# A DLRM tower on one core: one-hot compares against constants in PSUM, table splits through ScalarE's rounding, and a turn moved between lookup couples

## The chip, the cores and the metric

The kernel runs on one core of one Trainium2 chip. The metric is the device time of one execution in microseconds (us). The runs of the kernel before gave a median of 362.38 us (three runs, 361.42 to 363.37). Shorter is better.

## The reference, cut to what matters

```python
e = stack([tbl_f[ids[:, f]] for f in range(26)], axis=1)     # [2048, 26, 128], tables of 1000 to 125000 rows
T = concatenate([r_dense[:, None, :], e], axis=1)            # [2048, 27, 128]
Z = einsum('bnd,bmd->bnm', T, T)
z = Z[:, iu0, iu1]                                           # the 351 pairs above the diagonal
h = concatenate([z, r_dense], axis=1)
h = maximum(h @ W_top1 + b_top1, 0)                          # 479 -> 512
h = maximum(h @ W_top2 + b_top2, 0)                          # 512 -> 256
y = h @ W_top3                                               # 256 -> 1
```

## The kernel before, in words

The 2048 samples are 16 tiles of 128, taken two at a time: 8 units of 256 samples. For each unit all 27 vectors of a sample must stand transposed in the SBUF tile `T` (128 dimensions on the partitions). They come there in two ways.

**Gathers and turns.** Sixteen of the 26 embedding tables are read row by row: GpSimd issues one indirect DMA for each table and tile (line 425), TensorE transposes what landed (`turn`, line 767) in five rounds of three or four vectors for each tile, and ScalarE copies the result out of PSUM (`turn_out`, line 620).

**Lookups.** The ten smallest tables (1000 rows each) are held in SBUF as 8 chunks of 125 rows, and a lookup is a matmul with a one-hot matrix. DVE makes it (`compare`, line 464): for each chunk number c from 0 to 7 one TENSOR_SCALAR writes 1.0 where `ids_near`, the id less 8 times the partition's number, equals c. So one compare is eight instructions of 125 x 256, and its result is one of two buffers of `hot`. TensorE then runs 16 matmuls for a lookup (`look`, line 745): 8 chunks, each with a leading part `tab_hi` and a rest `tab_lo`, both stored in the rounded float32 format that TensorE reads fast. A table therefore has to be split first: DVE cuts the low 12 bits away (`lead`, lines 435 to 446), ScalarE copies that into `tab_hi` (`hi_out`, line 590), DVE subtracts it from the raw table into `tab_lo` in four instructions (`rest`, lines 448 to 458). Three tables (`WHOLE`: 1, 3, 5) are looked up raw in unit 0 and split during unit 0's work; the other seven are split one after another in the first 40 us, in three raw slots that are loaded anew by SP (`load_raw`, line 307) as they come free.

When `T` holds a tile, TensorE multiplies each sample's 27 vectors with themselves (`products`, line 776, 32 pairs of samples in four blocks that use the two PSUM banks of `gram_ps` in turn), DVE copies the result out (`gram_out`, line 490), SP writes it to HBM and reads it back as pairs on the partitions (`shuffle`), and two layers follow as matmuls (`layer1`, line 794, `layer2`, line 815).

**The order.** Every engine's program is written out by hand and runs in that order; semaphores tie them together. The loop of unit u on TensorE (lines 891 to 923) is: the products of tile (u, 0), then a first half with the rest of the turns of tile (u, 1), lookup couples 0 to 2 of unit u + 1 and layer 1 of unit u - 1; the products of tile (u, 1); and a second half with the turns of tile (u + 1, 0) and lookup groups 3 to 5. In the first half, from unit 1 on, couples 0 and 1 stand behind each other and the turn of round 2 follows them; the turn of round 3 stands behind half of layer 1. DVE and ScalarE have their own lists (lines 532 to 586 and 663 to 735). The look-up results and the turns share a ring of four PSUM banks, whose order is listed in `first_half` (line 225) and `second_half`.

A compare waits until the lookup two before it has been done (`hot_looked`, line 472), as there are two buffers. On DVE, each unit's first two compares come ahead of the copies of gram of tile (u, 0), four more behind them, two (in unit 0 one) ahead of the copies of tile (u, 1), two behind.

Of the kernel before, what the change touches and what calls it, by code (L numbers as in the profile page):

```python
# [13 lines left out]
P = 128  # L14
# [3 lines left out]
LOW_BITS = 12  # L18
# [45 lines left out]
def dlrm_tower(nc, r_dense, ids, tables, W1, b1, W2, b2, W3, out):  # L64
# [19 lines left out]
    WHOLE = (1, 3, 5)  # L84
    IDS_PLACE = 7
# [10 lines left out]
    assert NV % 2 == 1 and MC * PC == NV and KP <= P and 18 * NV <= 512 and dense_round == NR - 1  # L96
# [8 lines left out]
    with ExitStack() as ctx:  # L105
# [41 lines left out]
        raw_slots = [table_at(spare, 0), table_at(spare, CH * D), table_at(gram_flat, 2 * CH * D)]  # L147
# [3 lines left out]
        raw = [whole_raw[WHOLE.index(k)] if k in WHOLE else raw_slots[in_turn.index(k) % 3] for k in range(K)]  # L151
        top = [table_at(gram_flat, 0), table_at(gram_flat, CH * D)]
# [3 lines left out]
        top.append(table_at(mlp_ps[:].rearrange("p b f q -> p (b f q)"), 0))  # L156
# [23 lines left out]
        top_ready = sem("top_ready")  # L180
# [6 lines left out]
        dense_ready = sem("dense_ready")  # L187
        gram_done = sem("gram_done")
# [117 lines left out]
        def _(sp):  # L306
            def load_raw(k):
                if k not in WHOLE and in_turn.index(k) >= 3:
                    sp.wait_ge(lo_ready, in_turn.index(k) - 2)
# [66 lines left out]
            load_raw(8)  # L376
            sp.wait_ge(ids_rows_stored, 16)
            load_ids_near(1)
            load_raw(9)
            load_dense(0, 1)  # L380
            load_pair_weights(2)
            for u in range(END):
# [4 lines left out]
                if u == 0:  # L387

                    sp.wait_ge(lo_ready, split_count(WHOLE[0]))
                    load_pair_weights(0)  # L390
                    sp.wait_ge(lo_ready, split_count(WHOLE[1]))
# [42 lines left out]
        def _(dve):  # L434
            def lead(k):

                i = split_count(k) - 1
                dve.wait_ge(raw_landed[k], 32)
                if k in WHOLE:
                    dve.wait_ge(hot_looked, look_count(0, k))  # L440
                    dve.wait_ge(hi_ready, i)
                    dve.wait_ge(lo_ready, i)
                elif i >= 2:
                    dve.wait_ge(hi_ready, i - 1)
                nc.vector.tensor_scalar(top[2 if k in WHOLE else i % 2][:VP].bitcast(I32), raw[k][:VP].bitcast(I32),  # L445
                                        -(1 << LOW_BITS), None, ALU.bitwise_and).then_inc(top_ready, 1)

            def rest(k):

                i = split_count(k) - 1  # L450
                dve.wait_ge(top_ready, i + 1)
                if k in WHOLE:
                    dve.wait_ge(hi_ready, i + 1)
# [6 lines left out]
            def split(k):  # L460
                lead(k)
                rest(k)

            def compare(u, at):
# [25 lines left out]
            def gram_out(u, l):  # L490
                if u == 0 and l == 0:
                    dve.wait_ge(hi_ready, len(in_turn))
# [477 lines left out]
```

## Time and profile before

| | |
|---|---|
| median of three runs | 362.38 us (361.42 to 363.37) |
| the profiled execution | 361.68 us |
| its span, first to last instruction | 359.9 us |
| TensorE matmuls, busy share of the span | 95% |
| weight loads (beside the matmuls) | 89% |
| GpSimd | 71% |
| DVE (VectorE) | 62% |
| ScalarE | 48% |
| chain that ended last | 82% TensorE, 12% DVE, 2% issue, 2% ScalarE, 1% DMA |

The span is read in two stretches. Up to about 90 us the tables arrive, are split and are looked up for the first two units, and the engines wait for each other. From there on one unit is like the next, until the last gathers and the last layers end the work. A row of a chain gives the start in us, the length in us, and what ran; a group's row gives the line, engine, operation, tile written <- tiles read, shapes and count, then busy us in total and mean ns of one, then idle time ahead of it.

### The profile page before, as it was taken

Reading aid. Unit: us, or ns where it says so; the run is one execution under the profiler, and the core shown is the slowest. Engines: PE = TensorE matmul, PEld = TensorE weight load, DVE = VectorE, ACT = ScalarE, POOL = GpSimd, SP = SyncE. Lnnn points to the kernel's source line nnn. Section 1 sums busy time; section 2 is a strip of 40 time slices with the busy share of each in tenths; the row PEclk is TensorE's granted clock in tenths of the full one; section 3 lists DMA queues with packets and bytes.
Section 4 is the critical chain, followed back from the end, with each engine's and each line's share of the span. In section 5 each row is a group of like instructions: output and inputs, shape, how many; then the busy total and the mean of one; then the engine's idle time right before and its main releaser. Section 6 shows DMA issues by size and latency. Waiting matters only on the chain.

```text
span 359.9 us, 9930 instructions
## 1 busy us (share of the span) xinstructions
PE 340.8 (95%) x4044; PEld 318.8 (89%) x4044; DVE 224.8 (62%) x815; ACT 173.2 (48%) x220; POOL 255.1 (71%) x263
## 2 busy tenths in 40 slices
PE   3998699779999999999999999999999999999997
PEld 1897699769989999999989999999989999998896
DVE  3989968886825667384946568383946569344121
ACT  4267736562467325761357424861357423562511
POOL 6777777777777777777777777777777777777100
PEclk9999999989999999999999999999999999999999
DMA  7996242354625621255224621255224422253430
GB/s 212 266 248 201 59 136 54 80 136 119 192 60 129 175 62 48 71 146 160 53 58 114 171 80 51 60 138 171 54 58 105 131 54 53 60 136 95 83 47 18
DMA packets 45878, 39.07 MB, mean 109 GB/s; under 512 B 32930, under 2 KB 39113, under 8 KB 45834
## 3 DMA queue, kind: packets, MB, share of 16 engines
q1 hardware_dynamic: 36014, 21.40, 22.4%
q0 software_dynamic: 8192, 16.79, 17.9%
q8 instruction: 32, 0.52, 0.6%
q10 hardware_dynamic: 1628, 0.25, 0.5%
q14 instruction: 12, 0.10, 0.1%
HBM read 32.40 MB, written 6.02 MB: 107 GB/s over the span
## 4 chain that ended last, share of the span: by engine, by line
PE 82%; DVE 12%; issue 2%; ACT 2%; DMA 1%; SPq 0%; DVEq 0%; ACTq 0%
PE look_ps L763 33%; PE gram_ps L790 15%; PE mlp_ps L810 13%; DVE hot L474 8%; PE look_ps L773 7%; PE mlp_ps L820 7%; PE look_ps L754 3%; DVE tab_lo L456 2%; PE look_ps L831 1%; DVE mlp_ps L445 1%; PE look_ps L853 1%; ACT T L625 1%; DMA ids_all<-in_ids_dram 1%; ACT T L613 1%; DVE gram L445 1%
## 5 line engine op out<-in xcount | busy, mean ns | idle before, releaser
L425 POOL DMA_INDIRECT rows<-in_tbl_dram,ids_all x240 | 237.0, 987 | 73.2 <-issue 70.1
L474 DVE TENSOR_SCALAR hot<-ids_near 125x256 fp32r<-125x256 f16 x640 | 148.3, 302 | 42.3 <-PE look_ps L763 35.1
L763 PE MATMUL look_ps<-hot,tab_hi 125*128 125x256 f32 x616 | 154.6, 291 | 8.3 <-DVE hot L474 4.7
L763 PE MATMUL look_ps<-hot,tab_lo 125*128 125x256 f32 x616 | 150.4, 284 | 0.0
L763 PEld LDWEIGHTS look_ps<-hot,tab_hi 125*128 125x128 f32 x616 | 117.9, 191 | 11.0 <-issue 4.7
L763 PEld LDWEIGHTS look_ps<-hot,tab_lo 125*128 125x128 f32 x616 | 118.3, 192 | 0.1
L625 ACT COPY T<-look_ps 128x384 f32<-128x384 f32 (+1 forms) x80 | 84.0, 1098 | 54.8 <-PE look_ps L773 54.8
L617 ACT COPY T<-look_ps 128x512 f32<-128x512 f32 x32 | 38.8, 1211 | 79.2 <-PE look_ps L763 79.2
L497 DVE COPY gram<-gram_ps 128x486 f32<-128x486 f32 (+1 forms) x64 | 38.7, 607 | 39.4 <-PE gram_ps L790 35.6
L790 PEld LDWEIGHTS gram_ps<-T 128*54 128x54 f32 x2048 | 54.0, 131 | 7.8 <-issue 4.0
L790 PE MATMUL gram_ps<-T 128*54 128x54 f32 x2048 | 56.2, 215 | 2.5 <-DVE gram L497 1.7
L773 PE MATMUL look_ps<-ident,rows 128*128 128x128 f32 x272 | 41.4, 277 | 0.0
L810 PE MATMUL mlp_ps<-pairs,w 117*128 117x256 f32 x168 | 41.0, 379 | 0.0
L773 PEld LDWEIGHTS look_ps<-ident,rows 128*128 128x128 f32 x272 | 31.5, 141 | 2.4
L810 PEld LDWEIGHTS mlp_ps<-pairs,w 117*128 117x128 f32 x168 | 30.2, 190 | 3.3
L487 DVE COPY dense<-T 128x128 f32<-128x128 f32 x16 | 4.8, 301 | 36.4 <-ACT T L625 36.4
L640 ACT ACTIVATE h<-mlp_ps,bias 128x128 f32<-128x128 f32 x56 | 16.1, 378 | 20.9 <-PE mlp_ps L810 20.9
L820 PE MATMUL mlp_ps<-w,h 128*128 128x256 f32 x112 | 25.4, 380 | 0.0
L820 PEld LDWEIGHTS mlp_ps<-w,h 128*128 128x128 f32 x112 | 20.8, 190 | 2.6
L425 POOL DMA_INDIRECT rows<-in_tbl_dram,ids_first x16 | 17.3, 1082 | 5.8 <-issue 4.6
L602 ACT ACTIVATE ids_near<-ids_near,minus_row 125x2560 f16<-125x2560 f16 x7 | 17.1, 2442 | 0.0
L810 PE MATMUL mlp_ps<-dense,w 128*128 128x256 f32 x56 | 16.7, 379 | 0.0
(74 smaller groups left out, 140.8 us busy)
## 6 DMA issues: line engine op xcount, KB each, us to landing
dots<-gram SPq DMA_DIRECT2D x28, 182.2 KB
ids_near<-ids_rows SPq DMA_DIRECT2D x7, 640.0 KB
rows<-in_tbl_dram,ids_all POOLq DMA_INDIRECT x240, 2.6
T<-in_tbl_dram SPq DMA_DIRECT2D x5, 448.0 KB
pairs<-dots SPq DMA_DIRECT2D x14, 117.0 KB
rows<-in_r_dense_dram SPq DMA_DIRECT2D x16, 64.0 KB
gram<-in_tbl_dram SPq DMA_DIRECT2D x2, 448.0 KB
pairs<-dots SPq DMA_DIRECT2D x7, 104.0 KB
```

The costliest lines, as they stand in the source:

```text
L425: pool.indirect_dma_start(rows[:, t % 2, place[n], :], None, tables[n - 1], bass.IndirectOffsetOnAxis(ap=index[:, n - 1:n].bitcast(U32), a ...
L474: eq = nc.vector.tensor_scalar(hot[:VP, at % 2, c], ids_near[:VP, u % 2, k], float(c), None, ALU.is_equal)
L497: nc.vector.tensor_copy(gram[:, :, :, l * NI + first:l * NI + end], gram_ps[:, b % 2, 0:2 * (end - first) * NV] .rearrange("p (i s n) -> p ...
L602: nc.scalar.activation(ids_near[:VP, u % 2], ids_near[:VP, u % 2], ACT.Identity, bias=minus_row[:VP]).then_inc(ids_relative, K)
L617: nc.scalar.copy(T_unit(u)[:, :, :, n0:n1 + 1:n1 - n0].rearrange("p l q n -> p n l q"), src.rearrange("p (n l q) -> p n l q", n=2, l=2)).t ...
L625: nc.scalar.copy(T_tile(u, l)[:, :, n:n + cnt].rearrange("p q n -> p n q"), look_ps[:, bank_of(("turn", u, l, r)), 0:cnt * P].rearrange("p ...
L640: relu = nc.scalar.activation(by_sample[:, g], by_pair[:, g], ACT.Relu, bias=bias1[:, f:f + 1])
L763: mm = pe.matmul(dst, w[:VP, k, c], hot[:VP, slot, c], start=(c == 0 and half == 0), stop=(c == CH - 1 and half == 1))
L773: mm = pe.transpose(look_ps[:, bank, i * P:(i + 1) * P], rows[:, l, place[n], :], ident[:])
L790: mm = pe.matmul(gram_ps[64 * g:64 * g + 2 * NV, b % 2, at:at + 2 * NV], src[:, g, i], src[:, g, i], start=True, stop=True)
L810: mm = pe.matmul(mlp_ps[:, f * 2 // F1C, f % 2], w1[:kk, c, f * P:(f + 1) * P], rhs, start=(c == 0), stop=(c == PC))
L820: mm = pe.matmul(mlp_ps[:, 0, l], h1[:, c, l * P:(l + 1) * P], w2[:, c], start=(c == 0), stop=(c == F1C - 1))
```

## The change

- **Compares.** From unit 1 on a compare is one TENSOR_TENSOR of 125 x 8 x 256 elements: the ids, repeated for the eight chunks, against eight constants that lie in columns 500 to 507 of PSUM bank 1 of `gram_ps`, repeated for the 256 samples. DVE writes the constants once, after the compares of unit 0, with eight memsets of one column. Unit 0 keeps the old form.
- **Two waits for TensorE.** The products write that bank too, in blocks 1 and 3. Block 0 of the first tile waits for the constants; block 1 of every tile of units 0 to 6 waits until the first two compares (first tile) or the first eight (second tile) of the next unit are done.
- **Splits.** ScalarE copies the raw table into `tab_hi`, rounding as it writes; DVE subtracts `tab_hi` from the raw table. The masking instruction and its buffers are gone, which makes room for five raw slots instead of three. ScalarE casts in the order of `LEADING`, ahead of the splits: tables 0 to 4 before its first lookup eviction.
- **Order.** In the first half from unit 1 on, the turn of round 2 stands between couples 0 and 1, that of round 3 between couples 1 and 2, and layer 1 has one turn in it instead of two. In unit 0 compare 7 now comes ahead of the products of tile (0, 1), the split of table 1 ahead of the dense copy. SP loads eight tables before it waits, and the small weights later.

```diff
+    LEADING = (0, 1, 2, 3, 4, 6, 5, 7, 8, 9)
-        raw_slots = [table_at(spare, 0), table_at(spare, CH * D), table_at(gram_flat, 2 * CH * D)]
+        raw_slots = [table_at(spare, i * CH * D) for i in range(2)] + [table_at(gram_flat, i * CH * D) for i in range(3)]
...
+        steps = gram_ps[:, 1, 500:500 + CH]
...
+        def hi_count(k):
+            return LEADING.index(k) + 1
-        def split_count(k):
+        def lo_count(k):
             return looked.index(k) + 1
...
             if u > 0:
-                return [("turn", u, 1, 0), ("turn", u, 1, 1), ("look", u + 1, 0), ("look", u + 1, 1),
-                        ("turn", u, 1, 2), ("look", u + 1, 2), ("turn", u, 1, 3), ("turn", u, 1, 4)]
+                return [("turn", u, 1, 0), ("turn", u, 1, 1), ("look", u + 1, 0), ("turn", u, 1, 2),
+                        ("look", u + 1, 1), ("turn", u, 1, 3), ("look", u + 1, 2), ("turn", u, 1, 4)]
...
-            for k in range(6):
+            for k in range(8):
                 load_raw(k)
             load_dense(0, 0)
-            load_raw(6)
-            load_small_weights()
-            load_raw(7)
+            load_raw(8)
...
-            load_raw(8)
+            load_raw(9)
             sp.wait_ge(ids_rows_stored, 16)
             load_ids_near(1)
-            load_raw(9)
             load_dense(0, 1)
+            load_small_weights()
...
-            def lead(k):
...
+            def split(k):
+                dve.wait_ge(hi_ready, hi_count(k))
                 if k in WHOLE:
                     dve.wait_ge(hot_looked, look_count(0, k))
                 for c in range(0, CH, 2):
                     minus = nc.vector.tensor_tensor(tab_lo[:VP, k, c:c + 2], raw[k][:VP, c:c + 2],
-                                                    top[2 if k in WHOLE else i % 2][:VP, c:c + 2], ALU.subtract)
+                                                    tab_hi[:VP, k, c:c + 2].bitcast(F32), ALU.subtract)
...
-                for c in range(CH):
-                    eq = nc.vector.tensor_scalar(hot[:VP, at % 2, c], ids_near[:VP, u % 2, k], float(c), None,
-                                                 ALU.is_equal)
+                if u == 0:
+                    for c in range(CH):
+                        eq = nc.vector.tensor_scalar(hot[:VP, at % 2, c], ids_near[:VP, 0, k], float(c), None,
+                                                     ALU.is_equal)
+                else:
+                    if u == 1 and at == 0:
+                        dve.wait_ge(steps_ready, CH)
+                    near = ids_near[:VP, u % 2, k:k + 1].to_broadcast([VP, CH, Q])
+                    eq = nc.vector.tensor_tensor(hot[:VP, at % 2], near, steps[:VP].rearrange(
+                        "p (c q) -> p c q", q=1).to_broadcast([VP, CH, Q]), ALU.is_equal)
...
+            dve.wait_ge(ids_t_ready, UNITS)
+            for c in range(CH):
+                nc.vector.memset(steps[:, c:c + 1], float(c)).then_inc(steps_ready, 1)
             compare(1, 0)
             dense_out(0, 0)
             compare(1, 1)
...
                 if u == 0:
+                    split(WHOLE[0])
                     dense_out(u, 1)
-                    lead(WHOLE[0])
-                    compare(u + 1, 6)
-                    rest(WHOLE[0])
-                else:
-                    compare(u + 1, 6)
-                    compare(u + 1, 7)
+                compare(u + 1, 6)
+                compare(u + 1, 7)
+                if u > 0:
                     dense_out(u, 1)
                 gram_out(u, 1)
                 if u == 0:
-                    lead(WHOLE[1])
-                    compare(u + 1, 7)
-                    rest(WHOLE[1])
+                    split(WHOLE[1])
                 compare(u + 1, 8)
                 if u == 0:
-                    lead(WHOLE[2])
+                    split(WHOLE[2])
                 compare(u + 1, 9)
-                if u == 0:
-                    rest(WHOLE[2])
...
             def hi_out(k):
-                i = split_count(k) - 1
-                act.wait_ge(top_ready, i + 1)
-                nc.scalar.copy(tab_hi[:VP, k], top[2 if k in WHOLE else i % 2][:VP]).then_inc(hi_ready, 1)
+                act.wait_ge(raw_landed[k], 32)
+                nc.scalar.copy(tab_hi[:VP, k], raw[k][:VP]).then_inc(hi_ready, 1)
...
-            hi_out(0)
+            for k in LEADING[:5]:
+                hi_out(k)
             look_out(0, 0)
-            hi_out(2)
...
             turn_out(0, 0, 0)
-            hi_out(4)
-            hi_out(6)
+            hi_out(5)
+            hi_out(7)
             look_out(0, 2)
             turn_out(0, 0, 1)
-            hi_out(7)
+            hi_out(8)
             make_relative(1)
-            hi_out(8)
             look_out(0, 3)
             turn_out(0, 0, 2)
             hi_out(9)
...
+                if t == 0 and b == 0:
+                    pe.wait_ge(steps_ready, CH)
+                if b == 1 and u < END:
+                    pe.wait_ge(hot_ready, K * (u + 1) + (2 if l == 0 else 8))
...
                 look(u + 1, 0)
+                turn(u, 1, 2)
+                look(u + 1, 1)
+                turn(u, 1, 3)
                 if u > 0:
-                    look(u + 1, 1)
-                    turn(u, 1, 2)
                     look(u + 1, 2)
                     layer1(u - 1, 0, 8)
-                    turn(u, 1, 3)
-                    layer1(u - 1, 8, 12)
                     turn(u, 1, 4)
-                    layer1(u - 1, 12, 16)
+                    layer1(u - 1, 8, 16)
```

## Rows read from the trace of the kernel before

**Rows 1.** The page's part 1: busy us of each engine, share, instructions.

```profile
PE 340.8 (95%) x4044; PEld 318.8 (89%) x4044; DVE 224.8 (62%) x815; ACT 173.2 (48%) x220; POOL 255.1 (71%) x263
```

**Rows 2.** TensorE's waits: who waited for whom, us in total, times, longest.

```profile
PE look_ps L763 <- DVE hot L474: 4.7, 9, 1.2
...
PE look_ps L763 <- DVE tab_lo L456: 2.0, 1, 2.0
```

**Rows 3.** The chain of waits in unit 2: start us, us, what.

```profile
126.69 1.93 PE look_ps L763 x16
128.72 1.93 DVE hot L474 x8
130.79 4.06 PE look_ps L763 x32
134.85 0.44 PE look_ps L773 x4
...
139.17 3.46 PE mlp_ps L810 x16
142.63 0.33 PE look_ps L773 x3
...
167.58 1.93 PE look_ps L763 x16
```

**Rows 4.** Groups of DVE's instructions by line and form.

```profile
L474 DVE TENSOR_SCALAR hot<-ids_near 125x256 fp32r<-125x256 f16 x640 | 148.3, 302 | 42.3 <-PE look_ps L763 35.1 <-ACT ids_near L597 2.8 <-issue 1.9
...
L456 DVE TENSOR_TENSOR tab_lo<-T,gram 125x256 fp32r<-125x256 f32 x20 | 7.2, 420 | 0.2
...
L487 DVE COPY dense<-T 128x128 f32<-128x128 f32 x16 | 4.8, 301 | 36.4 <-ACT T L625 36.4
L507 DVE TENSOR_TENSOR mlp_ps<-mlp_ps,bias 128x512 f32<-128x512 f32 x7 | 4.8, 684 | 3.1 <-PE mlp_ps L820 3.1
L445 DVE TENSOR_SCALAR gram<-T 125x1024 int32<-125x1024 int32 x5 | 3.5, 705 | 0.0
```

**Rows 5.** The chain of waits from 27 to 48 us, last lookup and products of unit 0.

```profile
41.30 2.17 PE look_ps L763 x16
...
44.31 3.55 PE gram_ps L790 x128
```

**Rows 6.** The timeline of ScalarE from 30 us on: start us, us, what.

```profile
30.10 1.23 ACT L617 COPY T<-look_ps 128x512 f32<-128x512 f32 x1 [2.38 <-PE look_ps L763]
31.06 1.31 ACT L625 COPY T<-look_ps 128x512 f32<-128x512 f32 x1
32.11 1.12 ACT L593 CAST tab_hi<-gram 125x1024 fp32r<-125x1024 f32 x1
33.10 2.45 ACT L602 ACTIVATE ids_near<-ids_near,minus_row 125x2560 f16<-125x2560 f16 x1
```

**Rows 7.** The chain of waits from 48 to 90 us, unit 0's second half.

```profile
64.31 2.04 PE gram_ps L790 x72
...
77.67 2.73 PE look_ps L763 x16
...
85.25 0.67 DVE gram L497
```

**Rows 8.** Stretches of 2 us; after POOL busy come granted clock (1.00 is full), DMA share, GB/s.

```profile
76.00:78.00 2.00, 0.33 (x3) 0.36 (x4) 1.91 (x8) 1.31 (x3) 1.56 (x2) 1.00 0.77 185
78.00:80.00 2.00, 2.00 (x16) 2.00 (x14) 1.51 (x7) 0.00 (x0) 1.52 (x2) 0.74 0.47 119
80.00:82.00 2.00, 1.84 (x23) 1.47 (x24) 1.50 (x7) 1.57 (x2) 1.50 (x2) 0.50 0.32 72
```

**Rows 9.** The gathers: line 425's group, its least, median and most, landing, and the last.

```profile
L425 POOL DMA_INDIRECT rows<-in_tbl_dram,ids_all x240 | 237.0, 987 | 73.2 <-issue 70.1
...
L425 POOL DMA_INDIRECT rows<-in_tbl_dram,ids_all x240: 940/945/1934, 25.0 to 333.9; - x120
...
DMA to landing us min/median/max: 2.4/2.6/8.5
...
333.91 0.94 POOL L425 DMA_INDIRECT rows<-in_tbl_dram,ids_all  x1 [0.30 <-issue]
```

More of the change, by code:

```diff
@@ L17 @@
 MAX_ROUND = 4
-LOW_BITS = 12
 BLOCKS = 4
@@ L95, in dlrm_tower @@
     assert VP * CH == V and VP <= P and V <= 2048 and D == P and F1C == 4 and F2C == 2 and K % 2 == 0
-    assert NV % 2 == 1 and MC * PC == NV and KP <= P and 18 * NV <= 512 and dense_round == NR - 1
+    assert NV % 2 == 1 and MC * PC == NV and KP <= P and 18 * NV <= 500 and dense_round == NR - 1
     w1_pieces = pair_weight_pieces(NV, HALF, MC)
@@ L150, in dlrm_tower @@
         in_turn = [k for k in range(K) if k not in WHOLE]
-        raw = [whole_raw[WHOLE.index(k)] if k in WHOLE else raw_slots[in_turn.index(k) % 3] for k in range(K)]
-        top = [table_at(gram_flat, 0), table_at(gram_flat, CH * D)]
+        raw = [whole_raw[WHOLE.index(k)] if k in WHOLE else raw_slots[in_turn.index(k) % len(raw_slots)] for k in range(K)]
         look_ps = psum("look_ps", [P, RING, 512], F32)
@@ L187, in dlrm_tower @@
         dense_ready = sem("dense_ready")
+        steps_ready = sem("steps_ready")
         gram_done = sem("gram_done")
@@ L307, in load_raw @@
             def load_raw(k):
-                if k not in WHOLE and in_turn.index(k) >= 3:
-                    sp.wait_ge(lo_ready, in_turn.index(k) - 2)
+                if k not in WHOLE and in_turn.index(k) >= len(raw_slots):
+                    sp.wait_ge(lo_ready, in_turn.index(k) - len(raw_slots) + 1)
                 src = tables[onehot[k]].rearrange("(p c) d -> p c d", c=CH)
@@ L387, in _ @@
                 if u == 0:
-                    sp.wait_ge(lo_ready, split_count(WHOLE[0]))
+                    sp.wait_ge(lo_ready, lo_count(WHOLE[0]))
                     load_pair_weights(0)
-                    sp.wait_ge(lo_ready, split_count(WHOLE[1]))
+                    sp.wait_ge(lo_ready, lo_count(WHOLE[1]))
                 shuffle(u)
@@ L434, in _ @@
         def _(dve):
-            def lead(k):
-                i = split_count(k) - 1
-                dve.wait_ge(raw_landed[k], 32)
+            def split(k):
+                dve.wait_ge(hi_ready, hi_count(k))
                 if k in WHOLE:
                     dve.wait_ge(hot_looked, look_count(0, k))
[L441 to L453, printed above, removed]
                 for c in range(0, CH, 2):
                     minus = nc.vector.tensor_tensor(tab_lo[:VP, k, c:c + 2], raw[k][:VP, c:c + 2],
-                                                    top[2 if k in WHOLE else i % 2][:VP, c:c + 2], ALU.subtract)
+                                                    tab_hi[:VP, k, c:c + 2].bitcast(F32), ALU.subtract)
                 minus.then_inc(lo_ready, 1)
-            def split(k):
-                lead(k)
-                rest(k)
             def compare(u, at):
@@ L491, in gram_out @@
                 if u == 0 and l == 0:
-                    dve.wait_ge(hi_ready, len(in_turn))
+                    dve.wait_ge(lo_ready, len(in_turn))
                 if u > 0 and l == 0:
@@ L675, in _ @@
                                ).then_inc(ids_t_ready, cnt)
+            hi_out(6)
             look_out(0, 1)
             turn_out(0, 0, 0)
-            hi_out(4)
-            hi_out(6)
+            hi_out(5)
+            hi_out(7)
             look_out(0, 2)
             turn_out(0, 0, 1)
-            hi_out(7)
+            hi_out(8)
             make_relative(1)
-            hi_out(8)
             look_out(0, 3)
@@ L695, in _ @@
                 look_out(u + 1, 0)
+                turn_out(u, 1, 2)
+                look_out(u + 1, 1)
+                turn_out(u, 1, 3)
                 if u > 0:
-                    look_out(u + 1, 1)
-                    turn_out(u, 1, 2)
                     look_out(u + 1, 2)
                     h1_out(u - 1, 0)
-                    turn_out(u, 1, 3)
                     turn_out(u, 1, 4)
@@ L714, in _ @@
                 turn_out(u + 1, 0, 1)
-                if u == 0:
-                    hi_out(WHOLE[1])
                 look_out(u + 1, 3)
@@ L758, in look @@
                     if u <= 1:
-                        pe.wait_ge(hi_ready, split_count(k))
-                        pe.wait_ge(lo_ready, split_count(k))
+                        pe.wait_ge(hi_ready, hi_count(k))
+                        pe.wait_ge(lo_ready, lo_count(k))
                     for c in range(CH):
@@ L898, in _ @@
                 look(u + 1, 0)
+                turn(u, 1, 2)
+                look(u + 1, 1)
+                turn(u, 1, 3)
                 if u > 0:
-                    look(u + 1, 1)
-                    turn(u, 1, 2)
                     look(u + 1, 2)
                     layer1(u - 1, 0, 8)
-                    turn(u, 1, 3)
-                    layer1(u - 1, 8, 12)
                     turn(u, 1, 4)
-                    layer1(u - 1, 12, 16)
+                    layer1(u - 1, 8, 16)
                 else:
-                    turn(u, 1, 2)
-                    look(u + 1, 1)
-                    turn(u, 1, 3)
                     turn(u, 1, 4)
```

9 lines of the change are left out of this document (removed).

## The prediction

> **What bounds the kernel.** The page's busy line comes first: TensorE is busy 95% of the span, nothing else over 71% [rows 1]. So a saved microsecond elsewhere counts only where TensorE waits. Its list of waits puts most of its real stalls on DVE: the one-hot compares, 4.7 us in nine waits, and one wait of 2.0 us for a table's low part [rows 2]. Two places then matter: the start (up to 90 us), and one spot in every later unit.
>
> The chain in unit 2 shows that spot [rows 3]. A lookup of sixteen matmuls takes 2.17 from its first start to its drained end [rows 5]; the first one here ends at 126.69 + 1.93 = 128.62, so it began at 126.45. Two lookups use up both buffers of `hot`, the third compare can start only when the first lookup has ended (128.72), takes 1.93, and TensorE restarts at 130.79. Four lookups (two rounds) stand in a row there before a turn of 0.44. A lookup costs TensorE 1.92 when nothing holds it (the first row's 1.93; the 4.06 for two includes a drained end). DVE thus produces a one-hot in 1.85 to 1.93 and TensorE eats one in 1.92: they are nearly matched. Any longer compare is paid at once.
>
> **The compare.** Before: eight instructions on 256 elements, 148.3 us / 80 = 1.85 each compare; a single one takes 302 ns, which is under what its 256 elements would cost at DVE's one-per-cycle slope, so they run at two per cycle [rows 4]. After, for units 1 to 7: one TENSOR_TENSOR of 2048 elements. The slope comes from two rows of that instruction: 256 elements 420 ns, 512 elements (PSUM in and out) 684 ns, so 264 ns for 256, and about 155 ns fixed [rows 4]. 2048 elements: 8 x 264 + 155 = 2.27 us; I take **2.28**. Below: 2.2, if the fixed part overlaps. Nothing in the rows excludes a rate of two per cycle (1.2 us) or a slower read of one PSUM word 256 times, for which I allow 2.6. The two TENSOR_TENSOR rows are nearest, one with PSUM operands, so 2.28 stays.
>
> **The later units.** With t = 0 at the first lookup's start, latencies as in rows 3: a compare starts 0.1 after the lookup that frees its buffer (128.72 against 128.62), a lookup starts 0.14 after its one-hot (130.79 against 130.65), and the next can start 1.92 after the one ahead of it. The turn now stands after lookups 1 and 3 (0-based), costing 0.42 and 0.33 [rows 3].
> - Compare 2: 2.27 to 4.55. TensorE would be free at 4.25 (2 x 1.92 + turn); lookup 2 starts 4.69.
> - Compare 3: 4.47 to 6.75; lookup 3 at 6.89 (free at 6.61).
> - Compare 4 after lookup 2's end 6.86: 6.96 to 9.24; turn done 9.14; lookup 4 at 9.38.
> - Compare 5 after lookup 3's end: 9.16 to 11.44; lookup 5 at 11.58 (free at 11.30), layer 1 at 13.50.
> Before, the same recurrence with 1.93 gives 4.34 for lookup 2 (the trace: 130.79 - 126.45 = 4.34) and 12.54 for the start of layer 1 (the trace: 139.17 - 126.45 = 12.72, with 0.2 of drain in it), 12.87 with the 0.33 of the turn that now stands ahead of it. The loss is 13.50 - 12.87 = 0.6 a unit. In the second half only lookup 8 is late, by 0.1. The moved turn issues nothing new: its four banks of look-ahead are long free, the gathers it waits for land far ahead. Six units have this form: 6 x 0.7 = **+4.2**. Block 1's new wait is free here, since layer 1 or layer 2 (3.46 us) stands between the last lookup and the products.
>
> **The start, unit 0.** The seven leads of 0.7 us [rows 4] leave DVE's queue, but each low part now waits for ScalarE's cast of its table. Tables 0 to 4 are cast early; of the rest, that of table 9 is last and stands behind a turn eviction. The ScalarE rows [rows 6] begin 0.4 sooner (the wait for the compare ahead of that lookup goes): eviction 29.7, turn 31.98, table 8's cast to 32.8, make_relative 2.45 to 35.15, lookup eviction to 36.25, turn to 37.3, table 9's cast to 38.15. Then four subtractions (7.2 / 5 = 1.44) to 39.7, the compare (1.8, still the old form) to 41.4, lookup 9 at 41.5. Before it starts at 41.30 [rows 5]: **+0.2**. The seven leads' five microseconds are swallowed by ScalarE's queue.
>
> Next DVE writes eight single-column constants: eight fixed parts, 0.07 each if overlapped, 0.155 if not, so 0.6 to 1.2; 0.8 taken, to 42.2. Compare (1,0) ends 44.5, the dense copy (0.3, [rows 4]) and compare (1,1) 47.0. The products of unit 0 began at 44.31 and took 3.55 unbroken [rows 5]. Now block 0 (6 of 32 pairs, 0.65) ends at 45.2 and block 1 waits for that compare: end 47.05 + 26/32 x 3.55 = 49.95, **+2.1** against 47.86. Behind this wait stand the whole TensorE queue and gram's copies, which DVE does after the compare anyway.
>
> Lookups 0 to 5 of unit 1 begin 0.35 after that (50.3) and, by the same recurrence (here both turns follow lookup 3), end at 64.0. Then DVE subtracts table 1 (to 63.1), copies dense, and makes compares 6 and 7, the last from 65.5 to 67.8: products (0,1) block 1, ready at 64.7, starts at 67.9 and ends 2.88 later, at 70.8. Before, the last piece of these products began at 64.31 and took 2.04, to 66.35 [rows 7]: **+4.4** so far. The second half gives some back, as no lead of a whole table stands there: lookup 6 at 71.5, table 3's subtraction to 73.0, compare 8 from lookup 6's end 73.8 to 76.1, table 5 to 77.4, compare 9 to 79.65, lookup 9 at 79.8 (77.67 before [rows 7]), its end 82.0. Compare (2,1) runs to 84.4, which holds block 1 of products (1,0), as no layer 2 stands in that unit: end 87.4 against 85.3, where the last copy of gram starts [rows 7]: **+2.1**.
>
> The clock: in the trace of before TensorE was nearly idle at 76 to 77.7, and its granted clock then fell, 0.74 and 0.50 in the next slices [rows 8] (0.50 is 1.2 of 2.4 GHz). That made lookup 9 take 2.73 instead of 1.92 to 2.17, in all some 1.3 us, which are in the 85.3 above. My sum after has none. The idle at 64.7 to 67.9 is longer, so I add one such loss: **+1.3** (0 to 2.6).
>
> Sum: 2.1 + 1.3 + 4.2 = +7.6. The profiled execution took 361.68 (span 359.9), 0.7 below the median of the runs; 361.7 + 7.6 = **369.3**. Its own range: 365 (compare 2.2, no clock loss) to 373 (both losses, 1.2 us of constants, more waits in unit 0).
>
> Of no cost by themselves: the removed wait for leads, the three raw slots in `gram` (earlier loads; the raw tables are not waited for), the small weights' later place in SP's queue (first needed by layer 1, two units on), SP's two waits for low parts in place of one split count (table 3's now comes at 73.0; the first shuffle behind it shifts with the products, which shift as much).
>
> **Rivals.** (A) *Faster: the compare is no slower than before.* By the same recurrences a compare of 1.88 would give the start -1.9 (no clock loss) and each unit -0.5, 361.7 - 4.9 = 357; at 1.2 us, 352. From -4.9 to +7.6 is 12.5 for 0.4 us of compare (31 for one), so it decides at about 2.04 us. For it: no row shows this shape. Against: both TENSOR_TENSOR rows. Chance 0.08.
> (B) *Faster: the gathers set the pace.* GpSimd issues 256 gathers back to back: mean 987 ns, median 945, least 940, plus 0.30 of issue [rows 9]; 32 per unit are 41.2 us by the mean, and TensorE's unit is 167.58 - 126.69 = 40.9 [rows 3]. The last begins at 333.91 and lands 2.6 later, not long before the end of the work that needs it. The new compare could free them (1.24 each, 39.7 per unit): if they set the pace, some 1.0 less in each of seven units, 355. Against: TensorE's list has no wait for a gather. Chance 0.05. The Trainium skill, "SBUF — State Buffer", section "SBUF: two separate sides", says a VectorE instruction in a mode of two ports locks GpSimd out of the pair they share, so descriptors wait; the spread from 940 up to 1934 ns agrees [rows 9], and by that rule these gathers get shorter, which I expect without gain.
> (C) *No difference:* the waits in unit 0 only take the place of the old ones (their 2.1 and the clock's 1.3 fall away) and each unit loses 0.25 instead of 0.7, as at 2.15 us a compare: +1.5, 363. Chance 0.09.
> (D) *Much slower:* reading PSUM beside TensorE's writes makes the compare 2.6: 0.32 at A's 31 us for one, 10 more, 379. Chance 0.04.
> My forecast: 0.74.
>
> **Numbers.** A difference of 0.5%, 1.8 us, is about what a measurement of this kernel can tell. Slower: forecast and D, 0.78; same 0.09; faster 0.13. The range leaves out A, B and D (0.17) and reaches over C: 363 to 373.5.
>
> **What would show it.** One TENSOR_TENSOR a compare of 2.28 (right) or below 2.04 (wrong in sign). TensorE waiting on `hot` three to four times in each first half, 0.2 to 0.45 each. Waits at the products' line for `hot` of about 1.8, 3.2 and 1.4 in units 0 and 1. Gathers near 945 mean. Table 9's cast ending near 38. If the unit is not longer than 40.9, the recurrence is wrong; if products (0,1) end before 66.3, the start is.

## The result and the profile after

The changed kernel takes 369.83 us in the median of ten runs (368.24 to 371.85), beside 361.86 for the kernel before (361.39 to 363.81): the ratio is 1.0208, with a 95% interval of 1.0181 to 1.0235. It is slower by 2.1%. Medians here are of all executions of a kernel, ratios of those in the usual, faster state alone: one of E6's six, 359.25, was in a slower one. The profiled execution took 369.96 with a span of 368.1, so 8.2 of span stand against the 359.9 of before.

The page's first part, the busy line, answers to [rows 1]: DVE has 19 us more, GpSimd 10 less, and DVE's instructions fall from 815 to 323.

```profile
PE 347.3 (94%) x4044; PEld 322.1 (88%) x4044; DVE 244.2 (66%) x323; ACT 172.4 (47%) x220; POOL 244.8 (66%) x263
```

TensorE's waits (us in all, times, longest) answer to [rows 2]. The wait for a low part is gone, the products now wait for compares, and `hot` holds lookups of both forms.

```profile
PE gram_ps L777 <- DVE hot L467: 4.3, 3, 3.1
PE look_ps L745 <- DVE hot L461: 3.5, 2, 2.6
...
PE look_ps L745 <- DVE hot L467: 1.1, 6, 0.2
```

The groups by line show the new compare, and the gathers of [rows 9].

```profile
L467 DVE TENSOR_TENSOR hot<-ids_near,gram_ps 125x2048 fp32r<-125x2048 f16 x70 | 157.5, 2283 | 31.4 <-PE look_ps L745 31.1 <-DVE gram_ps L542 0.2
...
L429 POOL DMA_INDIRECT rows<-in_tbl_dram,ids_all x240 | 227.9, 950 | 73.2 <-issue 70.7 <-PE look_ps L755 2.4
```

A compare takes 2283 ns, where eight short instructions took 1.85 us [rows 4]. A gather takes 950 ns in place of 987.

Next the chain of waits (start us, us, what), first in the start and then in unit 2, which answers to [rows 3, 5, 7].

```profile
41.58 3.77 PE look_ps L745 x16
...
45.44 2.30 DVE hot L467
...
47.78 2.83 PE gram_ps L777 x104
...
66.00 2.29 DVE hot L467
...
68.42 4.29 PE gram_ps L777 x104
...
83.83 2.30 DVE hot L467
...
86.27 2.82 PE gram_ps L777 x104
...
131.28 1.93 PE look_ps L745 x16
...
133.30 2.30 DVE hot L467
...
135.74 4.28 PE look_ps L745 x32
140.02 0.33 PE look_ps L755 x3
...
140.42 4.29 PE look_ps L745 x32
144.71 3.46 PE mlp_ps L797 x16
...
172.88 1.93 PE look_ps L745 x16
```

One unit, from 131.28 to 172.88, is 41.60 us; before it was 40.89 [rows 3]. So six units cost 6 x 0.71 = 4.3. The first lookup of unit 2 starts at 89.43 where it started at 85.55 (the 126.45 of [rows 3] less one unit): the start costs 3.9. The sum, 8.2, is the whole difference of the spans. In the start three blocks of 104 products (26 pairs, block 1 on) stand each behind a `hot` row: these are the new waits at work. The list has no fourth, so the 4.3 of the later units owe nothing to them. There the two couples behind the first lookup take 4.28 and 4.29, where two lookups that nothing holds take 3.84 (2 x 1.92).

### The profile page after: what moved, and what is told of

Same layout as the page of the kernel before. It is cut to its first block, busy times and chain, and to the rows that moved or that the text cites. A ratio compares the mean times of both kernels' runs of the same rounds, so it can differ in the third digit from the quotient of the medians.

```text
span 368.1 us, 9440 instructions
## 1 busy us (share of the span) xinstructions
PE 347.3 (94%) x4044; PEld 322.1 (88%) x4044; DVE 244.2 (66%) x323; ACT 172.4 (47%) x220; POOL 244.8 (66%) x263
## 4 chain that ended last, share of the span: by engine, by line
PE 84%; DVE 11%; issue 2%; ACT 1%; DMA 1%; SPq 0%; DVEq 0%; ACTq 0%
PE look_ps L745 35%; PE gram_ps L777 15%; PE mlp_ps L797 13%; DVE hot L467 7%; PE look_ps L755 7%; PE mlp_ps L807 7%; PE look_ps L736 3%; DVE hot L461 2%; DVE tab_lo L446 1%; PE look_ps L818 1%; PE look_ps L840 1%; DMA ids_all<-in_ids_dram 1%; ACT T L615 1%; PE gram_ps L818 0%; PE mlp_ps L818 0%
## 5 line engine op out<-in xcount | busy, mean ns | idle before, releaser
L429 POOL DMA_INDIRECT rows<-in_tbl_dram,ids_all x240 | 227.9, 950 | 73.2 <-issue 70.7
L467 DVE TENSOR_TENSOR hot<-ids_near,gram_ps 125x2048 fp32r<-125x2048 f16 x70 | 157.5, 2283 | 31.4 <-PE look_ps L745 31.1
L745 PE MATMUL look_ps<-hot,tab_hi 125*128 125x256 f32 x616 | 157.1, 294 | 6.9 <-DVE hot L461 3.5
L490 DVE COPY gram<-gram_ps 128x486 f32<-128x486 f32 (+1 forms) x64 | 38.8, 608 | 45.4 <-PE gram_ps L777 40.4
L777 PEld LDWEIGHTS gram_ps<-T 128*54 128x54 f32 x2048 | 55.6, 133 | 10.6 <-issue 8.2
L777 PE MATMUL gram_ps<-T 128*54 128x54 f32 x2048 | 58.0, 218 | 5.1 <-DVE hot L467 4.3
L461 DVE TENSOR_SCALAR hot<-ids_near 125x256 fp32r<-125x256 f16 x80 | 18.8, 304 | 5.6 <-PE look_ps L736 2.8
L429 POOL DMA_INDIRECT rows<-in_tbl_dram,ids_first x16 | 16.1, 1006 | 5.8 <-issue 4.6
```

The lines of the kernel that those rows point to most:

```text
L429: pool.indirect_dma_start(rows[:, t % 2, place[n], :], None, tables[n - 1], bass.IndirectOffsetOnAxis(ap=index[:, n - 1:n].bitcast(U32), a ...
L467: eq = nc.vector.tensor_tensor(hot[:VP, at % 2], near, steps[:VP].rearrange("p (c q) -> p c q", q=1).to_broadcast([VP, CH, Q]), ALU.is_equal)
L490: nc.vector.tensor_copy(gram[:, :, :, l * NI + first:l * NI + end], gram_ps[:, b % 2, 0:2 * (end - first) * NV] .rearrange("p (i s n) -> p ...
L745: mm = pe.matmul(dst, w[:VP, k, c], hot[:VP, slot, c], start=(c == 0 and half == 0), stop=(c == CH - 1 and half == 1))
L777: mm = pe.matmul(gram_ps[64 * g:64 * g + 2 * NV, b % 2, at:at + 2 * NV], src[:, g, i], src[:, g, i], start=True, stop=True)
```

## The experiments

### The long compare, taken out

E1 keeps the new splits, the new order and the casts, and gives every unit eight short instructions for a compare. The constants and both waits of the products go with it.

```diff
-                if u == 0:
-                    for c in range(CH):
-                        eq = nc.vector.tensor_scalar(hot[:VP, at % 2, c], ids_near[:VP, 0, k], float(c), None,
-                                                     ALU.is_equal)
-                else:
...
+                for c in range(CH):
+                    eq = nc.vector.tensor_scalar(hot[:VP, at % 2, c], ids_near[:VP, u % 2, k], float(c), None,
+                                                 ALU.is_equal)
...
-            for c in range(CH):
-                nc.vector.memset(steps[:, c:c + 1], float(c)).then_inc(steps_ready, 1)
...
-                if t == 0 and b == 0:
-                    pe.wait_ge(steps_ready, CH)
-                if b == 1 and u < END:
-                    pe.wait_ge(hot_ready, K * (u + 1) + (2 if l == 0 else 8))
```

> The changed kernel with the eight TENSOR_SCALAR instructions of 256 elements back in every unit; no constants in PSUM, no waits of the products for them. Split, ScalarE's casts and the moved turns stay. My theory (the compare's 2.28 us against 1.85 makes TensorE wait): a unit falls from 41.6 to 40.4 or 40.5 us, six of them give 7 back; the start gives back some 2 of its 3.9, as table 9's cast and the copies of gram behind two compares still hold it. 360 to 361.5 us. The gathers are then long again (985 ns mean) and their last lands near 336.5, so nothing under about 360 can come out. Rival (the waits, the casts or the turn order cost the time, not the compare): 366 or more. Rival A of the prediction, carried over (all else in the change is a gain): 357.

It took 358.54 (355.94 to 360.15, four runs), ratio 0.986 (0.9805 to 0.9916). The loss turns into a gain: the rest of the change is no loss by itself, and the loss comes with the compare's form and the waits it needs. The first lookup of unit 2 starts at 83.52 in its timeline: 5.9 sooner than in the changed kernel, 2.0 sooner than before. But the profile after that is a different one: from there to the end it takes 274.3 us (357.8 less 83.52), as the kernel before does (359.9 less 85.55), although no row of `hot` from the long compare is left to wait for. The page's fourth part gives the shares of the chain that ended last, and the list of waits names a transfer:

```profile
PE 52%; POOL 33%; issue 10%; DMA 3%; ACT 0%; DVE 0%; DVEq 0%
```

```profile
PE look_ps L744 <- DMA rows<-in_tbl_dram,ids_all: 1.3, 2, 0.8
```

The chain from 305 us on shows how: gather after gather, a landing, and the turn that needed it.

```profile
315.50 0.95 POOL rows L428
316.45 0.31 issue
316.75 3.96 DMA rows<-in_tbl_dram,ids_all
320.71 0.04 issue
320.76 0.55 PE look_ps L744 x3
```

GpSimd, in no part of the chain of before, sets the end here. With short compares a gather takes 988 ns on average, and the last starts at 333.1.

### The cast of table 9

E2 puts the cast of table 9 behind that of table 8, ahead of the 2.4 us of `make_relative`, in the changed kernel.

```diff
             hi_out(8)
+            hi_out(9)
             make_relative(1)
             look_out(0, 3)
             turn_out(0, 0, 2)
-            hi_out(9)
```

> The changed kernel with one ScalarE instruction moved: table 9's cast right behind table 8's, ahead of make_relative. My theory (table 9's cast at 37.2 holds the last lookup of unit 0, and the idle time of 2.6 us ahead of that lookup costs the clock): the lookup starts near 39.3 instead of 41.6 at full clock, and the total falls by 3 to 3.5 us, to 366.5 (365.5 to 367.5). Rival (the constants or the compare behind it hold unit 0 anyway): no change, 369.8.

It took 366.46 (365.67 to 367.17), ratio 1.0096 (1.007 to 1.0123). In the changed kernel ScalarE's timeline reads

```profile
32.75 2.42 ACT L592 ACTIVATE ids_near<-ids_near,minus_row 125x2560 f16<-125x2560 f16 x1
...
37.16 1.11 ACT L583 CAST tab_hi<-T 125x1024 fp32r<-125x1024 f32 x1
```

and DVE's timeline shows who waits for that cast (in brackets the idle time ahead of a row):

```profile
38.31 1.44 DVE L446 TENSOR_TENSOR tab_lo<-T,tab_hi 125x256 fp32r<-125x256 f32 x4 [2.23 <-ACT tab_hi L583]
39.66 1.82 DVE L461 TENSOR_SCALAR hot<-ids_near 125x256 fp32r<-125x256 f16 x8
41.48 0.12 DVE L542 MEMSET gram_ps<- 128x1 f32 x8
```

Its windows of 2 us (window, its length, then busy time and count of PE, PEld, DVE, ACT and POOL, granted clock, DMA share, GB/s) show what the idle stretch did:

```profile
38.00:40.00 2.00, 0.98 (x9) 0.74 (x7) 1.69 (x6) 1.91 (x4) 1.45 (x2) 1.00 0.23 63
40.00:42.00 2.00, 0.42 (x2) 0.45 (x3) 1.75 (x16) 0.55 (x1) 1.58 (x2) 0.73 0.24 60
42.00:44.00 2.00, 2.00 (x11) 2.00 (x11) 2.00 (x1) 0.00 (x0) 1.50 (x2) 0.50 0.27 67
```

TensorE stood nearly still from 38.98 to 41.58, the granted clock fell to 0.50 (1.2 of 2.4 GHz), and the lookup that then came took 3.77, where [rows 5] have 2.17. DVE in its turn stood idle for 1.01 us ahead of compare (1,1), at 45.44, whose buffer that lookup held. In E2's chain the subtraction starts two microseconds sooner, and everything behind it:

```profile
36.10 1.38 DVE tab_lo L446 x4
37.48 1.93 DVE hot L461 x8
39.42 0.24 DVE gram_ps L542 x8
...
44.51 2.87 PE gram_ps L777 x104
```

The products of tile (0, 0) end at 44.51 + 2.87 = 47.4 in place of 50.6, as early as before [rows 5]; the first lookup of unit 2 starts at 86.07, 0.5 behind the kernel before in place of 3.9; and the gain is still there at the end (366.46 against 369.83, 3.4). So with the long compare most of the start's 3.9 hung on the place of one cast.

### The constants in SBUF

E3 keeps the one-instruction compare and puts its eight constants into SBUF; no product shares a bank with them, so their waits go.

```diff
+        steps = sb("steps", [P, CH], F32)
...
-        steps = gram_ps[:, 1, 500:500 + CH]
...
-                if t == 0 and b == 0:
-                    pe.wait_ge(steps_ready, CH)
-                if b == 1 and u < END:
-                    pe.wait_ge(hot_ready, K * (u + 1) + (2 if l == 0 else 8))
```

> The changed kernel with the eight constants in SBUF instead of PSUM, and without the products' waits for the constants and the compares. My theory (the length of one TENSOR_TENSOR of 2048 elements is the cost, wherever its constants lie): the compare stays 2.28 us, a unit 41.6; only units 0 and 1 lose some waiting, and part of it comes back at the copies of gram, which stand behind the same compares on DVE. 367 to 369 us. Rival (the products' waits are the main cost): 362 to 364. Rival (reading PSUM makes the compare long): compare under 2.1 us, unit under 41.

It took 431.67 (428.87 to 435.22), ratio 1.1927 (1.1872 to 1.1983): the expectation missed by over 60 us. The groups and the waits name it:

```profile
L429 POOL DMA_INDIRECT rows<-in_tbl_dram,ids_all x240 | 306.5, 1277 | 73.1 <-issue 71.9 <-PE look_ps L755 1.2
...
L467 DVE TENSOR_TENSOR hot<-ids_near,steps 125x2048 fp32r<-125x2048 f16 x70 | 158.1, 2289 | 78.6 <-PE look_ps L745 73.8 <-issue 4.4 <-DVE steps L542 0.2
```

```profile
PE look_ps L755 <- DMA rows<-in_tbl_dram,ids_all: 45.6, 23, 5.1
```

The compare is as long as with PSUM (2289 against 2283 ns); the gathers are a third longer, and TensorE waits 45.6 us for rows. The sum closes: 240 gathers of 327 ns more are 78 us, of which the changed kernel has some 20 to spare (the table below), and the span grows by 59 (427.1 against 368.1). The timelines of GpSimd and of DVE, side by side:

```profile
157.20 1.89 POOL L429 DMA_INDIRECT rows<-in_tbl_dram,ids_all  x1 [0.30 <-issue]
159.39 2.12 POOL L429 DMA_INDIRECT rows<-in_tbl_dram,ids_all  x1 [0.31 <-issue]
161.82 0.94 POOL L429 DMA_INDIRECT rows<-in_tbl_dram,ids_all  x1 [0.30 <-issue]
...
155.93 4.77 DVE L467 TENSOR_TENSOR hot<-ids_near,steps 125x2048 fp32r<-125x2048 f16 x2 [2.09 <-PE look_ps L745]
```

The two compares run from 155.93 to 160.70. The two gathers that start within them end about 0.8 after them (159.09 and 161.51; the first compare ends near 158.3); the next, with no compare beside it, takes 0.94. (One that began at 155.95, with the first compare, still took 0.94.) So the constants' place in PSUM, which costs the products' waits, is what leaves the gathers alone. The Trainium skill, "SBUF — State Buffer", section "SBUF: two separate sides", says that a VectorE instruction with two SBUF inputs takes the port pair that it shares with GpSimd against a GpSimd operation that reads SBUF, and that the other one is blocked for that instruction. A gather reads its list of rows, `ids_all`, from SBUF. The trace agrees as to the means: 1277 ns for a gather with both inputs in SBUF, 950 with one of them in PSUM; the one gather that was not drawn out stays unexplained.

### The turns

E4 puts the turns of rounds 2 and 3 of the changed kernel back where they were; E5 moves them in the kernel before and changes nothing else there.

```diff
-                turn(u, 1, 2)
-                look(u + 1, 1)
-                turn(u, 1, 3)
                 if u > 0:
+                    look(u + 1, 1)
+                    turn(u, 1, 2)
                     look(u + 1, 2)
                     layer1(u - 1, 0, 8)
+                    turn(u, 1, 3)
+                    layer1(u - 1, 8, 12)
                     turn(u, 1, 4)
-                    layer1(u - 1, 8, 16)
+                    layer1(u - 1, 12, 16)
```

> The changed kernel with the turns of rounds 2 and 3 and their evictions back in their old places from unit 1 on. My theory (DVE sets the pace of the first half, so a turn between lookup couples runs in time that TensorE would wait): each of six units gets 0.3 to 0.4 us longer, 41.9 to 42.0, and the total is 372 (371.3 to 372.6). Rival (the moved turns give nothing): 369.8. Rival (they cost): less than 369.

It took 371.69 (370.52 to 373.03), ratio 1.0245 (1.0209 to 1.0282). The two intervals of E4 and the changed kernel overlap; by the chain of unit 2 (173.11 less 131.18 for the start of the first lookup) a unit is 41.93 in place of 41.60, which is 2.0 for six of them and agrees with the medians' 1.9 and with the expectation.

> The kernel before with the two turns moved between the lookup couples (evictions and bank order with them), nothing else. By the recurrence a unit loses its wait of 0.4 us (the third lookup starts when the turn ends), 40.4 to 40.5 us, six units 2.6 us. My theory now (the gathers are a second bound just behind TensorE): the last gather still lands near 336.5, TensorE comes to wait for rows near the end, and only 1 to 1.5 us are left: 360.5 to 361. Without that bound: 359.3. Rival (moved turns give nothing under the old compare): 362.

It took 360.46 (359.9 to 360.98), ratio 0.9932 (0.9911 to 0.9954). Its chain has no row of `hot` between the couples any more: the pair of lookups is one piece of 3.84 in each unit, and a unit is 40.65 (126.61 to 167.26), 0.24 less than before.

```profile
126.61 3.84 PE look_ps L760 x32
...
167.26 3.84 PE look_ps L760 x32
```

The time is close to the one expected, but not for the reason given: beside the 362.96 of the kernel before on that chip the gain is 2.5, about the 2.6 that was forecast without a second bound, and TensorE's list for E5 has no wait for rows. So the gathers don't hold E5 back, and 0.24 a unit, 1.4 in all, is the whole difference of the profiled spans (358.5 against 359.9).

So the moved turns are worth 0.33 a unit with the long compare and 0.24 with the short one, 0.4 to 0.7% in all (the ratios of E4 and of the changed kernel, and E5's). It fills a hole that a compare leaves, but the new compare makes a larger hole than the turn fills.

### The splits alone, and with the cast mended

E8 is E4's order with short compares (the new splits alone, with unit 0's order on DVE). E7 is E1 with the cast of table 9 at E2's place.

```diff
             hi_out(8)
+            hi_out(9)
             make_relative(1)
...
-            hi_out(9)
```

> The kernel before with the new split alone (ScalarE's rounding casts, five raw slots, SP's new order, unit 0's DVE order): old compare, turns in their old places. If the gathers bound the run with the old compare and the moved turns (358.5), the turns are worth nothing there, and this one takes the same, 358.5 to 359.5. Rival (that run's gain over the kernel before came from the turns): 361 to 362.

It took 359.49 (359.05 to 360.17), ratio 0.9909 (0.9888 to 0.993), a unit 40.96 (123.88 to 164.84 in its chain), the last gather at 332.9. The first lookup of unit 2 starts at 82.77, 2.8 sooner than before, while the units are as long as before: the new splits are the gain. Whether the turns add to it is not settled, as the interval overlaps that of E1. TensorE's list has no wait for rows here either.

> The changed kernel with the old compare everywhere and table 9's cast early. For TensorE alone this is 3 to 3.5 us less than with that cast late (358.5): 355. My theory (the gathers bound the kernel once DVE uses the old compare): their end does not move, TensorE's wait for rows grows from 1.3 to 4 us or more, and the time is 357.5 to 358.5. Rival (gathers are no bound): 355.

It took 357.28 (356.15 to 358.72), ratio 0.9841 (0.9813 to 0.987), where 0.986 was E1's: the cast that gave 3.4 us with long compares gives 1.3 by the medians here, within the scatter of both. Its start did gain: the first lookup of unit 2 comes at 78.59, 4.9 sooner than E1's. The shares of its chain and its list of waits tell where that went:

```profile
PE 42%; POOL 38%; issue 12%; DMA 7%; ACT 0%; DVE 0%; DVEq 0%
```

```profile
PE look_ps L744 <- DMA rows<-in_tbl_dram,ids_all: 3.7, 5, 1.1
```

TensorE comes sooner and waits for rows: of the 4.9 the span keeps 1.3 (356.5 against 357.8), while the waits for rows go from 1.3 to 3.7 and GpSimd's share of the chain from 33 to 38%. The view of the gathers' line gives the start of the last one, and the span how far behind it the end lies:

| kernel | a gather, mean ns | last one starts, us | span, us | end behind it, us |
|---|---|---|---|---|
| before | 987 | 333.9 | 359.9 | 26.0 |
| changed | 950 | 323.6 | 368.1 | 44.5 |
| E1 | 988 | 333.1 | 357.8 | 24.7 |
| E5 | 985 | 333.3 | 358.5 | 25.2 |
| E7 | 978 | 331.0 | 356.5 | 25.5 |
| E8 | 988 | 332.9 | 357.6 | 24.7 |
| E3 | 1277 | 402.2 | 427.1 | 24.9 |

In none of these runs does the end come closer than 24.7 to the last gather, and the kernel before stood 1.3 from that. With short compares the gathers are the second bound, right behind TensorE: E1 and E7 wait for them, E5 and E8 come as near without a wait. The pace says the same: a gather of 988 and 0.30 of issue make 41.2 us for the 32 of a unit, above E5's unit of 40.65; at 950 they make 40.0, under the changed kernel's 41.60. In the changed kernel they have 20 us to spare.

### The products' waits alone

E9 is E1 with the wait of block 1, for the same counts of compares, though short compares don't need it.

```diff
+                if b == 1 and u < END:
+                    pe.wait_ge(hot_ready, K * (u + 1) + (2 if l == 0 else 8))
```

> The run with the old compare, plus the changed kernel's waits of block 1 of the products for the next unit's compares. It prices these waits by themselves; since the gathers may hide a difference in the total, the place to read is the start of unit 2's first lookup, 83.5 us without the waits. My theory (the waits cost only through the long compares ahead of them; the copies of gram stand behind the same compares on DVE anyway): 83.5 to 84.5, total 358 to 359.5. Rival (the waits themselves cost unit 0 its 2 to 3 us): 85.5 or later.

It took 360.22 (359.4 to 362.36), ratio 0.9938 (0.9917 to 0.9959). The waits are there,

```profile
PE gram_ps L764 <- DVE hot L459: 2.4, 3, 1.6
```

and the first lookup of unit 2 starts at 84.01, 0.5 later than E1's 83.52. The start is the one expected, the total is above its 358 to 359.5. The profiled spans are 358.0 and 357.8, with the ends 24.8 and 24.7 behind the last gather; the medians differ by 1.7, and the intervals of the ratios just miss each other. What the waits cost by themselves is 0.5 at the start of unit 2, and by the medians not settled. The waits stand at 2.4 us with short compares and at 4.3 with long ones.

### A mix

The long compare frees the gathers and the short one frees TensorE. E6 takes E2 and leaves the long form only to compares 0, 1, 6, 7 and 9 of a unit, 28 in all (from unit 2 on, the first two from unit 3 on), as compares 2 to 5 are those of the two couples that TensorE waits in (4.28 and 4.29 in the chain of the changed kernel's unit 2); block 1 waits where a long compare stands ahead. E10 adds the ninth of each unit (34 of 70).

```diff
+    WIDE = (0, 1, 6, 7, 9)
...
-                if u == 0:
+                if u < 2 or at not in WIDE or (u == 2 and at < 2):
...
-                if b == 1 and u < END:
+                if b == 1 and u < END and u + 1 >= (2 if l else 3):
```

> The changed kernel with table 9's cast early, and the one-instruction compare only where DVE has time: compares 0, 1, 6, 7 and 9 of units 2 to 7 (0 and 1 from unit 3), 28 of 70; the others in eight instructions. The products' wait stays where a long compare stands ahead of it. My theory (the long compare costs only where TensorE waits for it, and shortens the gathers): units 40.4 to 40.5 us, gathers 965 to 970 ns in the mean, TensorE's wait for rows gone or under 1 us: 353 to 355 us. Rival (any long compare comes back as a wait): 357 or more.

It took 354.6 (353.27 to 359.25, six runs), ratio 0.9755 (0.9729 to 0.9782). The time is the one expected, but the profiled execution (357.24, the second longest of the six) does not show the reason: a gather takes 979 ns where 965 to 970 was expected, a unit 40.98 (the first lookups start at 122.54 and 163.52) where 40.4 to 40.5 was, and TensorE still waits for rows:

```profile
PE look_ps L756 <- DMA rows<-in_tbl_dram,ids_all: 2.2, 3, 0.9
```

```diff
-    WIDE = (0, 1, 6, 7, 9)
+    WIDE = (0, 1, 6, 7, 8, 9)
```

> The mixed kernel with compare 8 of units 2 to 7 in one instruction as well, 34 of 70. By the recurrence its lookup is then 0.1 us late in each of six units, 0.6 us for TensorE; the gathers get a little shorter again (the 28 before brought 988 to 979 ns in the mean). My theory (the mixed kernel still waits for rows): the two cancel, 354 to 355, no difference to 354.6 that the runs can tell. Rival (the gathers alone set the time): 353 or less.

It took 354.5 (353.95 to 355.2, five runs), ratio 0.977 (0.975 to 0.979): no difference to E6 that these runs can tell. The groups and the waits of E10:

```profile
L430 POOL DMA_INDIRECT rows<-in_tbl_dram,ids_all x240 | 231.4, 964 | 73.2 <-issue 70.4 <-PE look_ps L756 2.7
...
L468 DVE TENSOR_TENSOR hot<-ids_near,gram_ps 125x2048 fp32r<-125x2048 f16 x34 | 76.7, 2283 | 14.6 <-PE look_ps L746 14.2 <-issue 0.3
```

```profile
PE look_ps L756 <- DMA rows<-in_tbl_dram,ids_all: 0.3, 1, 0.3
```

The gathers are 964 on average, a unit is 40.60 (79.53 to 120.13 in its chain), the last gather starts at 326.8 (E7: 331.0), the end lies 25.9 behind it, and the 3.7 us for which E7 waits for rows are 0.3. So E10's profile shows the reason, which E6's did not. This version beats the kernel before by 2.3% and the changed one by 4% (354.5 against 369.83, on other chips, where before had 362.94 and 361.86).

## Why the prediction was right, and where it was off

**Direction and size** came out: 369.3 predicted, 369.83 measured, for the reason given, a longer compare on a path where DVE and TensorE are nearly matched.

**The compare** was put at 2.28 from two rows of TENSOR_TENSOR [rows 4]; it measured 2.283. The Trainium skill, "VectorE: DVE Perf Modes", section "The perf-mode tier table (the rule you actually need)", gives fp32 `tensor_tensor` one element a cycle, with PSUM or without, and 2293 ns for 2048; both runs agree (2283 and 2289), with ids in f16 and constants in fp32. E1 takes the compare and its waits out: that is 10.3 us by the spans, 11.3 by the medians and 12.6 by the ratios, near the 12.5 that the prediction worked out for a compare shorter by 0.4. But it comes about otherwise than there. E1's start is 2.0 sooner than before (1.9 in rival A), while its later units gain nothing, where rival A had 0.5 for each: there the gathers set the pace.

**The later units** held step by step. Lookup 2 starts 4.71 after the first (135.74 less 131.03, that start being the drained end of 131.28 less 2.17; predicted 4.69), lookup 4 9.39 (9.38), layer 1 13.68 with the 0.2 of drain (13.50). Six units: +4.3 against +4.2. The sign named for it came only in part: three to four waits of 0.2 to 0.45 in each first half were to show, and in the whole run the list has six for the lookups' matmuls, none over 0.2.

**The start** came to +3.9 where the sum had +3.4. That this is so close is in part luck, as three of its terms were off. The *constants* were put at 0.8 us; eight of them took 0.12 in all, and the compare began 0.24 behind them, together below the lower bound of 0.6. The *clock losses* were one, behind the wait of the products of tile (0, 1): that one came (0.56 and 0.59 granted in the two windows from 68 on, 4.29 for 104 products that take 2.8), and a second one came that the prediction had not placed, ahead of lookup 9. It foresaw the cast of table 9 at 38.15 (38.27 in the trace) and lookup 9 at 41.5 (41.58), and priced the lookup at the full clock though TensorE had stood still. The *wait of the products of tile (0, 0)*, put at 1.85, was 0.28, as that lookup held TensorE in the meantime; the other two were 3.11 (3.2) and 0.93 (1.4). The products end at 50.62 (49.95), those of tile (0, 1) at 72.71 (70.8), those of tile (1, 0) at 89.09 (88.7 with the one clock loss). The saved constants bought nothing, as compare (1,1) had to wait for the slow lookup. "Table 9's cast: +0.2" was the step whose price was furthest off: E2 shows 3.4 us behind it.

**Rival A** (a compare no slower) fell by the duration. **Rival B** fell as a forecast: the new compare does free the gathers (950 ns, as the prediction expected), and nothing is gained by it, since TensorE is later than they are. But the argument against it, that TensorE's list has no wait for a gather, hid how near the limit was: E1 and E7 wait 1.3 and 3.7 us for rows, with spans only 2.1 and 3.4 under that of the kernel before. The rival's own figures, 41.2 us of gathers a unit against 40.9 of TensorE, had said as much. E1's own expectation (360 to 361.5) was too high: the start gave back 5.9 us and not 2, and the end came 24.7 behind the last gather. **Rivals C and D** fell by the unit and by the duration.

**What stays open:** the cost of the products' waits alone (E9), and so how the start's 5.9 between E1 and the changed kernel divide between the compare's length and these waits, as no run has the long compare with neither waits nor longer gathers; and what within a gather waits for the compare in E3; the rows show only when it ends, and one gather that was not drawn out.

## What to carry to other kernels

When two engines are nearly matched, cost a fused instruction by its whole duration against the slot in the pipeline, not by the number of instructions it saves: 8 short ones at 1.85 us beat one at 2.28 here by 10 to 13 us in all. Ask for each of its uses whether someone waits for it: the mixed kernel with 34 of them gains by keeping the long form only where TensorE's list shows no wait for it. Before taking microseconds off the bound, measure how far the next bound lies behind it: here the distance of the end from the last gather (26.0 us, with 24.7 the least) said it, and a list of waits without a row for it did not.

## What the runs showed of the hardware

- A TENSOR_TENSOR with both inputs in SBUF drew out gathers that GpSimd issued beside it from 0.94 to 1.89 and 2.12 us; with one input in PSUM the mean gather was 950 ns. One place of eight constants is worth 62 us here (431.67 against 369.83).
- With short compares in all units a gather took 978 to 988 ns on average, against 950 beside the long ones: 7 to 9 us over 240 gathers.
- Eight single-column memsets into PSUM took 0.12 us together in the changed kernel, 59 ns each.
- Two stretches in which TensorE was nearly still for 2.6 and 3.1 us were each followed by windows of 2 us at a granted clock of 0.50 to 0.59; the same 16 matmuls that take 2.17 at the full clock then took 3.77.
